# Packing the diagonal blocks of causal attention by 32 queries instead of 64

### Which function is being tuned?

```python
x = L0_attn_x                                  # (2, 1024, 256), float32
xn = layernorm(x)
q = rope(rmsnorm(xn @ Wq.T))                   # 16 heads of 16
k = rope(rmsnorm(xn @ Wk.T))                   # 4 groups of 16, each shared by 4 heads
v = xn @ Wv.T
att = q @ k.T / math.sqrt(D)
att = where(causal, att, -inf)
att = softmax(50.0 * tanh(att / 50.0))
attn = (att @ v) @ Wo.T + bo
# ffn(xn): each token picks one of 64 tiles by sign scores, then a spline on 4 of its 256 channels
return x + attn + ffn(xn)
```

### Which lines change?

The diagonal block is packed by quarters of 32 queries. The last quarter sees 128 keys. The third sees 96, and the partitions that this leaves free hold the first quarter, which sees 32 keys. The second quarter sees 64 keys, two heads to a column block. That makes 2 x 128 + 64 = 320 columns a group of four heads, or 1280 a unit, in place of 1536. Each piece has its own score and value products, and one more copy of the values (`val_top`) is made by DMA, since the first quarter's keys now lie on partitions 96 to 127. The mask pattern and `masked_high` are built to match. The 14 and 8 filler products before the loop write `oacc` in place of a bank (after the loop has begun they would use a zeroed operand, but none is planned there), and GpSimd clears one more 128 x 128 tile, `zeros`. The order of tasks stays.

```diff
--- before.py
+++ after.py
@@ -72,13 +72,13 @@
 HELD = 2
 DIRECT = 8
 WARM = 14
-REWARM = 8
 POOLED = (1, 2, 3)
 EAGER = (0, 2, 3, 4, 5, 6, 8, 9, 36, 43)
 SPLIT = (35, 38, 39, 40, 41, 42, 44, 45, 48, 49, 50, 51, 52, 53, 56, 57, 62, 63, 64, 69)
 PRING = 4
 HALF = P // 2
-PACK = R * HALF + R // 2 * HALF
+QUARTER = P // 4
+PACK = 2 * R * QUARTER + R // 2 * QUARTER
 QRING = 4
 LAG = 3
 ORING = 4
@@ -393,8 +396,8 @@
 
 
             bank = t.rearrange("p (g r) q -> p g (r q)", g=G)
-            return (bank[:, :, 0:R * HALF].rearrange("p g (r q) -> p g r q", q=HALF),
-                    bank[:, :, R * HALF:PACK].rearrange("p g (r q) -> p g r q", q=HALF))
+            cuts = (0, R * QUARTER, 2 * R * QUARTER, PACK)
+            return [bank[:, :, c0:c1].rearrange("p g (r q) -> p g r q", q=QUARTER) for c0, c1 in zip(cuts, cuts[1:])]
 
         def used(t, u):
 
...
@@ -423,8 +426,9 @@
             for t in range(NT):
                 projected(sp, t)
                 if t:
-                    sp.wait_ge(val_moved, 16 * t)
+                    sp.wait_ge(val_moved, 32 * t)
                 sp.dma_start(val_low[HALF:P, t], val[0:HALF, t]).then_inc(val_moved, 16)
+                sp.dma_start(val_top[P - QUARTER:P, t], val[0:QUARTER, t]).then_inc(val_moved, 16)
                 if t < DIRECT:
                     continue
                 sp.wait_ge(combos_ready, t - DIRECT + 1)
@@ -468,20 +472,29 @@
                 ins.then_inc(pool_chain, 1)
...
+            link(nc.gpsimd.memset(masked_high[QUARTER:HALF, 0:QUARTER], MASKED))
+            nc.gpsimd.memset(masked_high[P - QUARTER:P, HALF:P - QUARTER], MASKED).then_inc(const_ready, 1)
+            pool.wait_ge(const_ready, 4)
+            nc.gpsimd.memset(zeros[:], 0.0).then_inc(zeros_ready, 1)
+            pool.wait_ge(zeros_ready, 1)
-                causal = probs[:, PRING - 1, 0:PACK // P].rearrange("p h q -> p (h q)")
+                causal = probs[:, PRING - 1].rearrange("p h q -> p (h q)")[:, 0:PACK]
-                upper = causal[:, 0:R * HALF].rearrange("p (r q) -> p r q", q=HALF)
-                lower = causal[:, R * HALF:PACK].rearrange("p (r q) -> p r q", q=HALF)
-                link(nc.gpsimd.affine_select(out=upper, in_=upper, pattern=[[0, R], [1, HALF]], compare_op=ALU.is_ge,
-                                             fill=HIDE, base=HALF, channel_multiplier=-1))
+                cuts = (0, R * QUARTER, 2 * R * QUARTER, PACK)
+                last, third, second = (causal[:, c0:c1].rearrange("p (r q) -> p r q", q=QUARTER) for c0, c1 in zip(cuts, cuts[1:]))
+                link(nc.gpsimd.affine_select(out=last, in_=last, pattern=[[0, R], [1, QUARTER]], compare_op=ALU.is_ge,
+                                             fill=HIDE, base=P - QUARTER, channel_multiplier=-1))
+                for k0, k1, q0 in ((0, P - QUARTER, HALF), (P - QUARTER, P, 0)):
+                    part = third[k0:k1]
+                    link(nc.gpsimd.affine_select(out=part, in_=part, pattern=[[0, R], [1, QUARTER]], compare_op=ALU.is_ge,
+                                                 fill=HIDE, base=q0, channel_multiplier=-1))
-                    half = lower[HALF * k:HALF * k + HALF]
-                    link(nc.gpsimd.affine_select(out=half, in_=half, pattern=[[0, R // 2], [1, HALF]], compare_op=ALU.is_ge,
-                                                 fill=HIDE, base=0, channel_multiplier=-1))
+                    half = second[HALF * k:HALF * k + HALF]
+                    link(nc.gpsimd.affine_select(out=half, in_=half, pattern=[[0, R // 2], [1, QUARTER]], compare_op=ALU.is_ge,
+                                                 fill=HIDE, base=QUARTER, channel_multiplier=-1))
...
@@ -744,19 +757,27 @@
                             last = nc.tensor.matmul(scores[:, R * g:R * g + R, :], kT[rows_of(g), kt], qT[rows_of(g), s],
                                                     start=True, stop=True)
                     else:
-                        hi, lo = packed(scores[:])
+                        last_q, third_q, second_q = packed(scores[:])
                         bank = scores[:].rearrange("p (g r) q -> p g (r q)", g=G)
                         for g in range(G):
                             nc.tensor.matmul(bank[:, g, 0:PACK], idb[:], causal_bf[:], start=True, stop=False,
                                              skip_group_check=True)
                         crossed_in()
                         for g in range(G):
-                            nc.tensor.matmul(hi[:, g], kT[rows_of(g), kt], qT[rows_of(g), s, :, HALF:P],
+                            nc.tensor.matmul(last_q[:, g], kT[rows_of(g), kt], qT[rows_of(g), s, :, P - QUARTER:P],
+                                             start=False, stop=False, skip_group_check=True)
+                        for g in range(G):
+                            nc.tensor.matmul(third_q[0:P - QUARTER, g], kT[rows_of(g), kt, 0:P - QUARTER],
+                                             qT[rows_of(g), s, :, HALF:P - QUARTER],
+                                             start=False, stop=False, skip_group_check=True)
+                        for g in range(G):
+                            nc.tensor.matmul(third_q[P - QUARTER:P, g], kT[rows_of(g), kt, 0:QUARTER],
+                                             qT[rows_of(g), s, :, 0:QUARTER],
                                              start=False, stop=False, skip_group_check=True)
                         for k in range(2):
                             for g in range(G):
-                                last = nc.tensor.matmul(lo[HALF * k:HALF * k + HALF, g], kT[rows_of(g), kt, 0:HALF],
-                                                        qT[rows_of(g), s, R // 2 * k:R // 2 * k + R // 2, 0:HALF],
+                                last = nc.tensor.matmul(second_q[HALF * k:HALF * k + HALF, g], kT[rows_of(g), kt, 0:HALF],
+                                                        qT[rows_of(g), s, R // 2 * k:R // 2 * k + R // 2, QUARTER:HALF],
                                                         start=False, stop=True, skip_group_check=True)
                 else:
                     groups = range(G // 2 * a, G // 2 * a + G // 2)
@@ -766,20 +787,27 @@
                             last = nc.tensor.matmul(scores[:, R * g:R * g + R, :], kB[:, kt, g, :],
                                                     qB[:, s % QRING, R * g:R * g + R, :], start=True, stop=True)
                     else:
-                        hi, lo = packed(scores[:])
+                        last_q, third_q, second_q = packed(scores[:])
                         bank = scores[:].rearrange("p (g r) q -> p g (r q)", g=G)
                         for g in groups:
                             nc.tensor.matmul(bank[:, g, 0:PACK], idb[:], causal_bf[:], start=True, stop=False,
                                              skip_group_check=True)
                         crossed_in()
                         for g in groups:
-                            nc.tensor.matmul(hi[:, g], kB[:, kt, g, :], qB[:, s % QRING, R * g:R * g + R, HALF:P],
+                            q = qB[:, s % QRING, R * g:R * g + R]
+                            nc.tensor.matmul(last_q[:, g], kB[:, kt, g, :], q[:, :, P - QUARTER:P],
+                                             start=False, stop=False, skip_group_check=True)
+                            nc.tensor.matmul(third_q[0:P - QUARTER, g], kB[:, kt, g, 0:P - QUARTER], q[:, :, HALF:P - QUARTER],
+                                             start=False, stop=False, skip_group_check=True)
+                        for g in groups:
+                            q = qB[:, s % QRING, R * g:R * g + R]
+                            nc.tensor.matmul(third_q[P - QUARTER:P, g], kB[:, kt, g, 0:QUARTER], q[:, :, 0:QUARTER],
                                              start=False, stop=False, skip_group_check=True)
                         for g in groups:
                             for k in range(2):
                                 h = R * g + R // 2 * k
-                                last = nc.tensor.matmul(lo[HALF * k:HALF * k + HALF, g], kB[:, kt, g, 0:HALF],
-                                                        qB[:, s % QRING, h:h + R // 2, 0:HALF], start=False, stop=True,
+                                last = nc.tensor.matmul(second_q[HALF * k:HALF * k + HALF, g], kB[:, kt, g, 0:HALF],
+                                                        qB[:, s % QRING, h:h + R // 2, QUARTER:HALF], start=False, stop=True,
                                                         skip_group_check=True)
                 last.then_inc(scores_ready, 2 if s < DIRECT else 1)
 
@@ -788,40 +816,61 @@
                 kt = s - s % TB + kb
                 pe.wait_ge(exp_done, u + 1)
                 if kb == s % TB:
-                    pe.wait_ge(val_moved, 16 * s + 16)
+                    pe.wait_ge(val_moved, 32 * s + 32)
                 if u == FIRST[s] and s >= 2:
```

(63 more changed lines are left out.)

### Where does the old version spend its time?

How to read it: one execution, slowest core, us unless ns; L and a number is a source line. 1 busy time by engine, 2 the same in 40 slices (tenths; PEclk the granted TensorE clock), 3 DMA queues, 4 the chain that set the end, 5 groups by cost and what they waited for, 6 DMA issues and landing times.

```text
span 301.6 us, 9681 instructions
## 1 busy us (share of the span) xinstructions
PE 255.5 (85%) x4112; PEld 159.1 (53%) x4134; DVE 179.8 (60%) x453; ACT 254.5 (84%) x181; POOL 164.1 (54%) x279
## 2 busy tenths in 40 slices
PE   8848779978999798979979999999986987759863
PEld 7433445544665454545536666666643656436552
DVE  2695563683753495566594978878364545634403
ACT  1514857697999989999999899989999999999970
POOL 6748338898391614386488899504246030372660
PEclk9987999999999999999999999999999999999978
DMA  5700000000000003410414066004400000001121
GB/s 157 278 13 3 3 9 7 7 2 2 3 2 7 3 2 70 93 24 3 60 34 91 6 91 93 7 2 89 93 4 2 2 0 4 0 2 72 72 75 67
DMA packets 25278, 11.72 MB, mean 39 GB/s; under 512 B 21842, under 2 KB 23956, under 8 KB 25236
## 3 DMA queue, kind: packets, MB, share of 16 engines
q1 hardware_dynamic: 24804, 10.88, 16.2%
q10 hardware_dynamic: 432, 0.23, 0.3%
HBM read 3.24 MB, written 2.10 MB: 18 GB/s over the span
## 4 chain that ended last, share of the span: by engine, by line
ACT 46%; PE 38%; issue 8%; DVE 6%; DMA 1%; POOL 0%; ACTq 0%; DVEq 0%
ACT probs L694 21%; ACT probs L676 15%; ACT probs L690 10%; PE oacc L803 7%; PE scores L744 7%; PE bank L906 3%; PE bank L840 2%; PE scores L750 2%; PE scores L754 2%; PE bank L851 2%; PE scores L758 1%; DMA xs<-x 1%; PE bank L892 1%; PE bank L834 1%; PE scores L772 1%
## 5 line engine op out<-in xcount | busy, mean ns | idle before, releaser
L676 ACT ACTIVATE probs<-probs 128x2048 f32<-128x2048 f32 (+1 forms) x72 | 131.2, 1831 | 0.2
L694 ACT ACTIVATE probs<-scores 128x2048 f32<-128x2048 f32 (+1 forms) x52 | 93.4, 1797 | 20.8 <-PE scores L758 10.4
L803 PE MATMUL oacc<-probs,val 128*32 128x128 f32 x1792 | 61.7, 280 | 2.4 <-ACT probs L676 2.4
L803 PEld LDWEIGHTS oacc<-probs,val 128*32 128x32 f32 x1792 | 46.6, 111 | 29.7 <-issue 23.7
L744 PE MATMUL scores<-qT,kT 32*128 32x512 f32 x224 | 31.9, 640 | 9.9 <-ACT probs L694 9.8
L690 ACT ACTIVATE probs<-scores 128x1024 f32<-128x1024 f32 (+1 forms) x40 | 37.4, 996 | 2.2 <-PE scores L766 1.9
L766 PE MATMUL scores<-qT,kB 128*128 128x512 bf16 x90 | 26.3, 381 | 13.6 <-ACT probs L694 6.4
L637 POOL TENSOR_TENSOR big<-chosen,delta 128x256 f32<-128x256 bf16 x16 | 9.3, 614 | 28.5 <-DVE delta L1336 28.5
L522 POOL TENSOR_TENSOR sq<-raw 128x640 f32<-128x640 f32 x6 | 7.6, 1270 | 26.5 <-DVE raw L1165 23.8
L1232 DVE TENSOR_TENSOR osum<-bank,suffix 128x272 f32<-128x272 f32 x16 | 7.1, 441 | 19.7 <-PE bank L892 19.7
L766 PEld LDWEIGHTS scores<-qT,kB 128*128 128x128 bf16 x112 | 8.0, 97 | 20.4 <-ACT probs L694 10.2
(11 more groups left out here) (187 smaller groups left out, 508.5 us busy)
## 6 DMA issues: line engine op xcount, KB each, us to landing
xs<-x SPq DMA_DIRECT2D x3, 512.0 KB, 4.9
out<-xs SPq DMA_DIRECT2D x3, 512.0 KB, 2.9
xs<-x SPq DMA_DIRECT2D x2, 256.0 KB, 4.2
val_low<-val SPq DMA_DIRECT2D x16, 32.0 KB, 1.8
out<-xs SPq DMA_DIRECT2D x4, 128.0 KB, 2.1
wproj_sb<-wproj SPq DMA_DIRECT2D x1, 384.0 KB, 4.3
wo_sb<-wo SPq DMA_DIRECT2D x1, 256.0 KB, 4.3
vec<-vectors SPq DMA_DIRECT2D x1, 136.0 KB, 6.2
```

Source lines behind the costliest of these rows:

```text
L676: nc.scalar.activation(pr, pr, ACT.Exp, scale=SOFT_CAP).then_inc(exp_done, 1)
L694: nc.scalar.activation(pr, sc, ACT.Tanh, scale=SCORE_SCALE).then_inc(tanh_done, 2)
L803: last = nc.tensor.matmul(acc, val[:, kt, g, :], probs[:, u % PRING, R * g + r, :], start=False, stop=(u == LAST[s]), skip_group_check=True)
```

### What were the times without the change?

| | |
|---|---|
| median of three runs | 304.94 us (302.15 to 305.12) |
| profiled execution | 303.18 us, span 301.6 us |
| TensorE busy | 255.5 us, 85% of the span |
| ScalarE busy | 254.5 us, 84% |
| VectorE / GpSimd busy | 179.8 us / 164.1 us |
| granted TensorE clock, mean | 0.981 |
| chain that ended last | ScalarE 46%, TensorE 38%, issue 8%, VectorE 6% |
| TensorE, scores of one diagonal unit near 68 us | mask product 0.82 us, then 0.71 us (8 instructions of 256 columns) and 0.47 us (16 of 128 columns) |

### What was predicted before the run?

TensorE was taken as nearly full from 46 to 200 us, ScalarE as full only later. +11 us less about 4, -1.5 us later and about +1 us first gave +6 us on 304.94: 311 us, range 304 to 318.

### Did it help?

New time over old: 1.0464, so slower.

The changed kernel takes 318.31 us (316.76 to 320.48) against 305.03 us, a ratio of 1.0464 with a 95% interval of 1.0408 to 1.052: 4.6% slower, 0.3 us beyond the top of the range. A median here is over all executions of a kernel, while a ratio and its interval leave out those more than 1.5% above the kernel's shortest. In all executions of the changed kernel the mean granted clock of TensorE was 0.935 to 0.944, against 0.981 in the profiled one before. The kernel before, timed again later, has executions of 306.5 to 308 us at a mean clock of 0.958 to 0.964 too: its clock also differs from one execution to the next.

A forecast was written before the change was run, and what follows sets the result against it.

The forecast's parts named there:

- Each diagonal unit costs TensorE 1.1 us more, 0.9 of it in the value products: Diagonal units: 128 value instructions at 17 ns replace 64, +0.9 us; scores +0.2 us; 17 us on TensorE in all.
- a line (13.5 ns): Value products of diagonal units: cost of one at 32 columns if the fall from 128 to 64 columns goes on.
- a floor (20 ns): Value products of diagonal units: cost of one at 32 columns if the cost stays flat below 64 columns.
- Ten diagonal units between 46 and 200 us cost 11 us, of which 4 are taken back: Stretch with TensorE nearly full: +11 us, of which its gaps and shorter ScalarE passes take back about 4.
- The first units add about 1 us: Start of the attention loop, diagonal units before 46 us: about 1 us added to the kernel's time.
- ScalarE gains 0.44 us a diagonal unit, and the four later units give 1.5 us back: Two ScalarE passes save 0.22 us each; where ScalarE is full, four later units gain about 0.4 us each, -1.5 us.

### Why was the prediction wrong?

The direction was right; the size, the cause and half of the place were not. Predicted were 311 us (304 to 318); measured were 318.31 us.

The main cause of the outcome is not the array time of the smaller products but two places in which TensorE ran slow or not at all. Of the 14.9 us that the last unit starts late in the profiled executions, 6.9 us are lost before the eleventh unit (unit 10), where the granted clock stays at half up to 40 us, and 6.75 us between the starts of units 36 and 46, the dense stage with four diagonal units, where TensorE stands still twice (1.0 and 1.4 us), by all signs for want of instructions, and gets half clock for 6.8 us.

- **"Each diagonal unit costs TensorE 1.1 us more, 0.9 of it in the value products."** This step failed in size. It took 17 ns an instruction at 32 columns, between a line (13.5 ns) and a floor (20 ns). At full clock the 128 instructions of a unit take 1.47 us (181.29 to 182.76 us) against 1.17 us for 64 before: 11.5 ns each, and 18.3 ns before. Part of the error is the measure, the busy time of a row divided by its count: it gives 20.5 ns before and 15.0 ns now (7.7 us for 512), inside the span, as it counts twice the time in which the end of one group and the start of the next overlap. The scores cost 0.22 us more, as estimated. That makes 0.5 us a unit, 8 us in place of 17. In the Trainium skill, "TensorE: Matmul & The Clock Gate", section "Wait — 56ns, not 53.3ns?", the start-to-start time of matmuls never drops below about 25 ns. Here 11.5 ns were measured, a mean over four column groups of the array, so that figure doesn't hold for this use. That such groups can work in parallel is in the Trainium skill, "TensorEngine Tiling (Array Packing)", section "Key Properties", and the trace agrees: 32 products of 204 ns in the mean pass in 0.46 us.
- **"Ten diagonal units between 46 and 200 us cost 11 us, of which 4 are taken back."** This step failed in mechanism: there is no even price for a diagonal unit. The four diagonal units between the starts of units 10 and 36 cost 1.1 us together, the four from unit 46 on 0.1 us, the four between units 36 and 46 cost 6.75 us. With these four alone packed by 64 the stage took 36.54 us, against 36.31 us before and 43.06 us in the changed kernel, and the kernel took 312.37 us (with the first four alone 312.69 us). The value product of a diagonal unit is now 128 products and 128 weight loads, 256 instructions, as many as a 16 KB load brings, in 1.5 us, while TensorE went on only 2.3 and 2.6 us after the start of the loads at 183.4 and 187.6 us. With the products of two quarters merged, 96 in place of 128 (their correct results are left out), the standstills and the half clock of that stage went, the stage took 37.88 us and the kernel 309.34 us. Without the extra copy of the values both standstills stayed, 1.0 and 1.8 us (316.43 us). The number of instructions alone isn't enough, though: with the old packing and each value product split in two, again 128 a unit, no standstill came and the stage took 38.34 us. Why the loads came late in the changed kernel stays open; the DMA engines were busy with a transpose from 181.6 us, but two other standstills (0.76 us at 61 us and 1.08 us at 243 us) ended 2.5 us after the start of a load too, with these engines nearly idle.
- **"The first units add about 1 us."** This was the largest miss: 6.9 us. The prediction never asked what the clock would do. With fillers alone in the idle time at 15 and 20 us the clock came back and unit 10 started at 69.90 us, against 76.43 us in the changed kernel, 69.50 us before, and 70.42 us in the kernel before with the same fillers. With tiles 0 to 3 by 64 it started at 69.72 us. So the low clock costs the time, and not the work of the new packing. That the new packing keeps the clock down isn't shown: with tiles 0 to 3 and 8 to 11 by 64 and without the extra copy the clock was at half from 22.9 to 43.4 us and unit 10 started at 76.41 us, and the kernel before with its value products split in two had half clock from 20.4 to 40.9 us. Why the clock doesn't come back there stays open. In the Trainium skill, "TensorE: Matmul & The Clock Gate", section "What's actually happening", the number of products at the low clock when a kernel starts is said to vary from run to run of the same kernel; no run here shows the start alone, but over ten executions of the kernel with merged products the mean clock of the whole varied from 0.945 to 0.987.
- **"ScalarE gains 0.44 us a diagonal unit, and the four later units give 1.5 us back."** The gain in work is there (1265 ns in place of 1488 for the exp), the gain in time is not: from unit 46 on nothing comes back, +0.1 us. From 200 to 250 us ScalarE is busy 47.37 us, where it was 50.00 of 50 us before. In the changed kernel (first fence) tanh now waits for the scores once the shorter exp is done; before (second fence) the longer exp covered them.

```profile
257.74 1.26 ACT L689 ACTIVATE probs<-probs 128x1280 f32<-128x1280 f32 x1
258.11 1.03 PE L787 MATMUL scores<-qT,kB 128*128 128x512 bf16 x4
...
259.25 1.88 ACT L707 ACTIVATE probs<-scores 128x2048 f32<-128x2048 f32 x1 [0.25 <-PE scores L787]
```

```profile
242.73 1.54 ACT L676 ACTIVATE probs<-probs 128x1536 f32<-128x1536 f32 x1
242.95 1.04 PE L766 MATMUL scores<-qT,kB 128*128 128x512 bf16 x4
...
244.10 1.93 ACT L694 ACTIVATE probs<-scores 128x2048 f32<-128x2048 f32 x1
```

What stays open: with both sets of tiles packed by 64 the kernel still took 315.24 us. Its profiled execution took 311.46 us, with a standstill of 2.67 us behind four copies of VectorE that took 3.07 in place of 1.04 us; the other three took 315.2 us or more at a mean clock of 0.951 to 0.956 in place of 0.978. The slow copies came in all three kernels that had tiles 0 to 3 by 64 and the new packing in others, with the extra copy of the values or without. One copy of the four took 2.36 us and ended 0.07 us after a GpSimd operation of 2.57 us, where such a copy takes 0.22 us in the mean, so it seems that GpSimd held it; no kernel tried that alone.

### What carries over to other kernels?

Before many small products replace a few larger ones, count the instructions and not only the columns: where TensorE has no slack, a unit that draws 256 instructions in 1.5 us uses as many as one load brings, and at each standstill of the changed kernel TensorE went on only about 2.5 us after the start of a load. Read the granted clock of the stages with idle gaps before predicting, over several executions: 20.5 us more of half clock cost 6.5 us here. And work saved on ScalarE is worth only what the scores behind it arrive early enough to use: here the passes of the diagonal units got 7.0 us shorter in sum (3.6 us in exp, 3.4 us in tanh), and units 46 to 70, four of them diagonal, got none of it.

### What was not expected of the hardware?

A product of 32 columns with its weight load costs 11.5 ns in the mean over four column groups, one of 64 columns 18.3 ns (1.17 us / 64) and one of 128 columns 31.6 ns (1.01 us / 32, from 170.98 to 171.99 us in the kernel before): the line doesn't bend down to 32. TensorE can stand still 0.8 to 1.8 us, even in the middle of a run of like products, with no semaphore to wait for, and goes on 2.3 to 3.0 us after the start of an instruction load. A VectorE copy of 0.22 us took 2.36 us beside a GpSimd operation and ended 0.07 us after it. And 22 fillers in idle time in place of 8 moved the half clock from 19.5 to 32.2 us and cut it from 24 to 3.4 us in the first 47 us, while the time of the whole kernel hardly changed (316.79 us), as the dense stage lost more.
